# One norm and one block layer of the first half moved ahead in a macaron block, with more unread transposes in TensorE's waits

### Which function is being tuned?

```python
def ffn(x):                        # gated, ternary weights, 128 -> 512 -> 128
    h = silu(tlin(x, w1_w, w1_s)) * tlin(x, w2_w, w2_s)
    h = gelu(tlin(h, h1_w, h1_s))
    h = gelu(tlin(h, h2_w, h2_s))
    return tlin(h, w3_w, w3_s)     # tlin(x, w, s) = (x @ w.T) * s

def attention_block(x):            # 16 heads of 64, phi(x) = elu(x) + 1
    x = x + linear_attention(layernorm(x) * ln1_g + ln1_b)   # causal; Wq, Wk, Wv, Wo
    h = layernorm(x) * ln2_g + ln2_b
    return x + gelu(h @ Wf1) @ Wf2

x = x + 0.5 * ffn(layernorm(x))                 # units A and B
x = x + attention_block(layernorm(x))           # norms aA, aB, fL, fR; layers F1, F2
x = x + 0.5 * ffn(layernorm(x))                 # units L and R, norms tL, tR
```

### What was edited?

It moves work of half L in the lists of three engines and adds transposes that nothing reads.

- TensorE computes F2 of L (`block_last`) before the outputs of chunk 3 instead of after them, and transposes its result (`back`) before the outputs' own transposes; the norm `tL` is transposed before `rows(1)` instead of after it.
- VectorE splits the odd parts of F1 (`low_hidden`) between the two masks of chunk 3, adds F2's result and takes the statistics of `tL` right after the division, ahead of `out_low`, and makes the low part of `tL` before `y(1)`.
- The residual on GpSimd waits for the scaled norm of its half instead of for `y`.
- Unread transposes: 38 instead of 20 ahead of the first norm; 10 new ones ahead of the projection, 2 instead of 6 ahead of the gates of L, and 6, 12 and 7 new ones ahead of the norm `fR`, of F1 of R and of H2 of L.

```diff
@@ -305,21 +305,22 @@
                 banks_ = [turn() for _ in range(5)]
                 place(("rows", 0), banks_.pop(2), "y", 0)
                 place_keys_values(n + 1, banks_)
+            if last_chunk:
+                place_last("F2", "L")
             place_outputs(n)
+            if last_chunk:
+                place_back("F2", "L", turn())
             if n == 2:
                 place_norm("fL", turn())
             if n in (1, 2):
                 place_keys_t(n + 1)
-            if last_chunk:
-                place_last("F2", "L")
             for j in range(2):
                 place(("OT", n, j), turn(), "out_lo", (n, j))
             if n == 2:
                 place_hidden("F1", "L")
-        place_back("F2", "L", turn())
         place(("proj", 1), turn(), "proj_rows", 1)
+        place_norm("tL", 6)
         place(("rows", 1), turn(), "y", 1)
-        place_norm("tL", 6)
         place_first("L")
         place_norm("fR", 7)
         place_hidden("F1", "R")
@@ -836,31 +837,36 @@
                         keys_values(n + 1, "V")
                     if not last_chunk:
                         state_step(n, 1)
+                    if last_chunk:
+                        block_last("L")
                     outputs(n)
+                    if last_chunk:
+                        back("F2", "L")
                     if n == 2:
                         norm("fL")
                     if n in (1, 2):
                         keys_t(n + 1)
-                    if last_chunk:
-                        block_last("L")
                     outputs_t(n)
                     if n == 2:
                         block_first("L")
-                back("F2", "L")
+                unread(10, ("proj", 1))
                 projection(1)
+                norm("tL")
                 rows(1)
-                norm("tL")
-
-
-                unread(6, ("g", "L", 0))
+
+
+                unread(2, ("g", "L", 0))
                 first("L", terms)
+                unread(6, ("T", "fR"))
                 norm("fR")
+                unread(12, ("F1", "R", 0))
                 block_first("R")
                 hidden_layer("H1", "L", terms, (0,))
                 hidden_layer("H1", "L", terms, (1, 2))
                 block_last("R")
                 hidden_layer("H1", "L", terms, (3,))
                 back("F2", "R")
+                unread(7, ("H2", "L", 0))
                 hidden_layer("H2", "L", terms, (0,))
                 norm("tR")
                 hidden_layer("H2", "L", terms, (1,))
@@ -876,7 +882,7 @@
                 back("W3", "R")
 
             pe.wait_ge(*done("ident", "ident"))
-            unread(20, ("T", "A"))
+            unread(38, ("T", "A"))
             norm("A")
             unread(8, ("g", "A", 0))
 
@@ -1272,8 +1278,8 @@
                         ins = nc.vector.tensor_copy(to, src)
                     ins.then_inc(*step("values_dve", (n, 1)))
 
-            def masked(n):
-                for h in range(2):
+            def masked(n, hs):
+                for h in hs:
                     dve.wait_ge(*done("pe_scores", ("S", n, h)))
                     for m in (1, 0):
                         if m == 0:
@@ -1369,7 +1375,10 @@
             keys_values(1)
             for n in range(NCH):
                 last_chunk = n + 1 == NCH
-                masked(n)
+                masked(n, (0,))
+                if last_chunk:
+                    low_hidden("F1", "L")
+                masked(n, (1,))
                 if n == 0:
                     dve.wait_ge(*done("root_aB", "once"))
                     scaled(y_tok, "aB", 1).then_inc(*step("block_in", "block_in"))
@@ -1380,18 +1389,17 @@
                     stats("fL")
                     keys_values(n + 1)
                     normalise("fL")
+                divided(n)
                 if last_chunk:
-                    low_hidden("F1", "L")
-                divided(n)
+                    added("F2", "L")
+                    stats("tL")
                 if n == 2:
                     norm_low("fL")
                 out_low(n)
-            added("F2", "L")
-            stats("tL")
             normalise("tL")
+            norm_low("tL")
             y(1)
             stats("fR")
-            norm_low("tL")
             gated_by_tanh("L", (0,))
             normalise("fR")
             gated_by_tanh("L", (1,))
@@ -1455,7 +1463,8 @@
             def residual(h):
 
                 own = slice(2 * h, 2 * h + 2)
-                pool.wait_ge(*done("y", h))
+
+                pool.wait_ge(*done("xn_fR" if h else "xn_fL", "xn"))
                 nc.gpsimd.tensor_tensor(x_tok[1][:, own, :], y_tok[:, own, :], x_tok[1][:, own, :], ALU.add).then_inc(*step("block_residual", h))
 
             pool.wait_ge(*done("power", "power"))
```

### What does the profiler show before the change?

How to read it: one execution, slowest core, us unless ns; L and a number is a source line. 1 busy time by engine, 2 the same in 40 slices (tenths; PEclk the granted TensorE clock), 3 DMA queues, 4 the chain that set the end, 5 groups by cost and what they waited for, 6 DMA issues and landing times.

```text
span 185.0 us, 4080 instructions; the slowest of 8 cores (182.6 to 185.0 us)
## 1 busy us (share of the span) xinstructions
PE 163.8 (88%) x1592; PEld 137.6 (74%) x1592; DVE 128.7 (70%) x274; ACT 119.3 (64%) x236; POOL 65.8 (36%) x65
## 2 busy tenths in 40 slices
PE   6499999999997989999997999998788669788981
PEld 6388777888775868787786988987787649678970
DVE  0978999999477789749688858389666595357210
ACT  3158779697957596859994484398612439376761
POOL 2524699999348205064000000030301325314330
PEclk9999999999999999999999999999999978999999
DMA  5899900000000000001564217013000000000101
GB/s 107 228 317 327 322 10 0 0 2 0 0 4 0 0 0 5 0 0 28 129 126 88 42 29 152 0 31 88 4 4 0 0 0 0 0 4 0 31 1 32
DMA packets 7059, 9.75 MB, mean 53 GB/s; under 512 B 896, under 2 KB 4480, under 8 KB 7040
## 3 DMA queue, kind: packets, MB, share of 16 engines
q1 hardware_dynamic: 7040, 9.48, 19.7%
HBM read 6.04 MB, written 0.26 MB: 34 GB/s over the span
## 4 chain that ended last, share of the span: by engine, by line
PE 63%; DVE 19%; ACT 7%; issue 4%; DMA 2%; POOL 2%; POOLq 0%; ACTq 0%
PE banks L642 20%; PE banks L595 14%; PE banks L609 8%; PE banks L588 5%; PE banks L703 5%; PE banks L746 4%; PE banks L783 3%; DVE ot L1298 3%; DMA x_tok<-in_x_prefix 2%; PE banks L764 2%; DVE xn L1138 2%; DVE kt L1260 1%; DVE gateLR L1227 1%; ACT vs L993 1%; DVE nh L1154 1%
## 5 line engine op out<-in xcount | busy, mean ns | idle before, releaser
L1446 POOL TENSOR_TENSOR alB<-fullAB,ahB 128x512 fp32r<-128x512 f32 x12 | 18.4, 1550 | 6.2 <-ACT ahB L953 4.5
L1446 POOL TENSOR_TENSOR alA<-fullAB,ahA 128x512 fp32r<-128x512 f32 x10 | 17.7, 1788 | 4.7 <-DVE ahA L1218 2.8
L966 ACT ACTIVATE ee<-banks 128x512 f32<-128x512 f32 x24 | 14.7, 612 | 7.2 <-PE banks L595 5.1
L952 ACT ACTIVATE fullAB<-banks,sc 128x512 f32<-128x512 f32 x16 | 11.1, 692 | 6.4 <-PE banks L642 6.4
L993 ACT COPY vs<-banks 64x520 f32<-64x520 f32 x16 | 9.4, 590 | 7.5 <-PE banks L703 7.3
L595 PE MATMUL banks<-wah,nh 128*128 128x512 f32 x32 | 13.2, 414 | 1.1 <-DVE nl L1156 1.1
L1260 DVE SCALAR_TENSOR_TENSOR kt<-ee,rr 128x512 f32<-128x512 f32 x16 | 10.6, 688 | 4.7 <-ACT rr L968 4.7
L703 PEld LDWEIGHTS banks<-vt,kt 64*64 64x64 f32 (+1 forms) x352 | 11.8, 135 | 2.4 <-issue 1.8
L703 PE MATMUL banks<-vt,kt 64*64 64x65 f32 (+1 forms) x352 | 13.1, 221 | 0.3 <-ACT vs L993 0.3
L1434 POOL TENSOR_TENSOR root_fL<-spread_fL,power 128x2 f32<-128x2 f32 x1 | 1.1, 1095 | 34.4 <-DVE spread_fL L1132 34.4
L642 PE MATMUL banks<-ahB,wh 128*128 128x512 f32 x32 | 12.9, 404 | 0.0
(11 more groups left out here) (211 smaller groups left out, 506.4 us busy)
## 6 DMA issues: line engine op xcount, KB each, us to landing
vs<-vt SPq DMA_DIRECT2D x16, 130.0 KB, 2.4
w_raw<-in_ternary SPq DMA_DIRECT2D x4, 512.0 KB, 8.9
a_raw<-in_attn SPq DMA_DIRECT2D x4, 512.0 KB, 13.4
w_raw<-in_ternary SPq DMA_DIRECT2D x3, 256.0 KB, 5.8
qo<-qf SPq DMA_DIRECT2D x3, 256.0 KB, 3.5
f_raw<-in_plain SPq DMA_DIRECT2D x1, 512.0 KB, 14.8
x_tok<-in_x_prefix SPq DMA_DIRECT2D x1, 256.0 KB, 3.9
x_tok<-in_x_own SPq DMA_DIRECT2D x1, 256.0 KB, 5.0
```

What stands on the lines that cost most here:

```text
L952: nc.scalar.activation(kept_full(job), src, ACT.Gelu, **scale).then_inc(*step("gelu_full", job))
L966: nc.scalar.activation(ee[k % NE][:, :], bank(job), ACT.Exp).then_inc(*step("exp", job))
L1446: nc.gpsimd.tensor_tensor(al[U][dst(kind)][:, m, :], kept_full(job), ah[U][dst(kind)][:, m, :].bitcast(F32), ALU.subtract).then_inc(*step( ...
```

### What were the times without the change?

| | |
|---|---|
| time, median of 3 runs | 187.3 us |
| the profiled execution: its own time, its span | 187.1 us, 185.0 us |
| busy share of the span: PE, DVE, ACT, POOL | 88%, 70%, 64%, 36% |
| granted TensorE clock from 148 to 150, 150 to 152, 152 to 154, 154 to 156 us | 1.00, 0.66, 0.50, 0.99 |
| TensorE busy in 132 to 136 us, 140 to 144, 144 to 148 | 2.41, 3.17, 3.02 of 4 us |

### Did it help?

New time over old: 0.9849, so faster.

The kernel after takes 184.51 us (median; 184.32 to 184.76) against 187.34 us for the kernel before on the same chip: a ratio of 0.9849, 95% interval 0.9820 to 0.9878, or 2.8 us. The profiled execution took 184.76 us with a span of 182.7 us. Now and then an execution is slower as a whole, with a lower clock on some cores (189.51 us among those of the kernel before); the ratios leave such executions out.

A forecast was written before the change was run, and what follows sets the result against it. No single engine was taken as full: chains across TensorE, VectorE and ScalarE set the order, with TensorE slow at two places. 187.3 - 1.5 - 1.2 = 184.6 us, 184.8 with new collisions; 183.0 to 186.8 held 8 times in 10.

The forecast's parts named there:

- the start: Before the first norm and first matmuls: TensorE's speed rises during the 38 transposes, saving 1.8 us, of which 1.5 is kept.
- the middle: From F2 of L's new place on: the earlier low part of tL and F1 of R's clock together gain 1.2 us.
- The norm tL: Its low part on VectorE no longer waits for rows and y, ending near 145.1 instead of 146.2, about 1 us gained.
- What took part of the start back: Of the start's 1.8 us only 1.5 is kept, because VectorE is nearly full from 18 to 46 us.
- The projection later: VectorE masks 0.75 us later and takes 1.3 us of statistics first, so the projection starts some 0.3 us later.
- The clock in the middle: F1 of R takes 2.90 us at the lower clock against 1.61; transposes should hold the clock; counted within 1.2 us.
- The side on which the kernel would have been slower: No speed rise in the 38 transposes, first norm 1.4 us late, projection 0.3 us later without gain: 189 us; slower: 0.04.

### Why the prediction held, and which of its steps did not

184.8 us was forecast and 184.51 measured, with a gain of 2.5 against 2.8 us. The sum held better than its terms, and in part by luck. It was read from one core, number 3, which had drawn the slowest start and a fall of the clock in the middle and so set the time. Between that core and the latest core of the kernel after, the start (from the first norm to H1) gained 1.44 us and the middle (from F1 of L to F2 of R) 1.19, against 1.5 and 1.2 in the forecast; in the mean over the eight cores it was 0.70 and 0.94.

The main cause has three parts. The norm tL ahead of the projection's rows takes 1.55 us off the path of every core, from the projection to the gates of L (5.86 to 4.31 us); with it alone put back this stretch took 5.86 us again, and the ratio to the kernel before went from 0.985 to 0.992, 1.3 us. The unread transposes in the middle keep TensorE at its upper clock level; without them the ratio was 0.994, 1.7 us lost, because single cores fall to the lower level and the slowest core is the time. The 38 transposes at the start fill TensorE's wait for the first norm, so that every core is at the upper level from the norm on, 0.8 us in the mean of the cores and up to 1.6 on one. These do not add up to the 2.8 us: the slowest core of an execution draws the one or the other fall of the clock, and F2's early place and the six transposes ahead of norm fR give 0.7 and 0.24 us back.

- **The start: right in sign, mis-sized, and with only one of two reasons.** The step said that the speed rises while the 38 transposes run, ahead of the norm, and that this saves 1.8 us, of which 1.5 remain. It does rise in them: they follow one another at 0.213 us at first, and at 0.109 from a moment between 4.6 and 7.7 us on, depending on the core. On the core that was slowest before, the stretch from the first norm to the second went from 6.70 to 5.04 us, 1.7; but in the mean over the eight cores it was 0.9, as the others had taken 5.03 to 6.19. Only that core first rose at 14 us. On six others TensorE reached the upper level with 20 transposes as well, then fell back behind its wait of 2.34 to 2.93 us for the norm, with a granted clock of 0.50 to 0.62 from 10 to 12 us. With 20 transposes put back the stretch spread from 5.03 to 6.88 us in the same three ways (six cores fell, one rose late, one did neither); with 38 it is 5.04 on all eight cores, the wait is at most 1.16 us, and none fell. The Trainium skill, "TensorE: Matmul & The Clock Gate", in "What's actually happening", says that the window over which the clock gate watches the engine is not reset when a kernel starts, so that the moment at which the clock rises varies. The traces agree in that the rise comes anywhere from 4.6 to 7.7 us on the eight equal cores of the kernel after.
- **What took part of the start back: the wrong holder.** The step gave 0.3 us back to VectorE's load later on. What took 0.2 back was sums over the weights on ScalarE, from which the kernel works out a flag that chooses its program: on core 2 the last of them ends at 21.29 us, and TensorE, whose matmul before started at 21.02 and would be followed 0.235 us later, starts the flag's product at 21.64; the stretch to H1 is 0.2 us longer on seven of eight cores.
- **The projection later: right in sign, mis-sized.** The step said 0.3 us, from VectorE's later masks and the statistics ahead of the outputs' low part. It is 0.7 on every core that had kept its clock before (11.8 against 12.5 us from F1 of L), and all of it stands there when the outputs start: 6.2 us after F1 of L before, 6.9 after, with 5.6 us from there to the projection in both. Two things end ahead of the outputs on core 2 of the kernel after, where they start at 134.17 us: VectorE's last mask at 133.71 (6.4 us after F1 of L, 5.6 before), and F2's twelve matmuls on TensorE, which need the low part that VectorE makes between the masks, start at 132.42 and end at 134.08. Which of the two holds the outputs no run separates. Behind them the statistics, which stand right ahead of the low part, take what F2 no longer costs. With F2 put back, the projection started after 11.8 us on five cores, but after 13.3 to 13.4 on three, whose granted clock fell to 0.50. The move is no gain by itself on a core that keeps its clock (from F1 of L to the gates of L 16.4 us with F2 put back, 16.9 in the kernel after); it shortens the wait ahead of the outputs.
- **The norm tL: right in kind, a little smaller.** The step had its low part end about 1.1 us sooner, the later projection included, as it no longer waits for rows and y. Projection to gates went from 5.86 to 4.31 us; with the projection's 0.7 taken off, 0.8 remain. Of the 1.55 us, 0.3 come with F2's early place: with F2 put back the stretch took 4.64.
- **The clock in the middle: right in kind, but read from one core.** The step took F1 of R at the lower clock, 2.90 against 1.61 us, as the usual case. Only three of eight cores fell there before, each 0.7 us slower from F1 to F2 of R (5.7 to 5.8 against 5.0 us). Without the transposes six of eight fell in the new order. One profile of each order suggests that the transposes are worth more in the new order than they would have been in the old one, as TensorE now waits in other places; they were not tried in the old one.
- **Missed: what the transposes cost.** The six ahead of norm fR come out of TensorE after the last gate matmul, and the norm waits for them: 5.03 instead of 4.79 us to F1 of R.
- **Missed: the changed wait on GpSimd.** The sum gave it nothing. With the residual waiting for y again, the scaling of norm fL took 1.08 instead of 0.61 us and that of norm fR 1.55 instead of 0.61, and the mean core ended 0.9 us later. In the kernel before only the first of the two collided; the new order, with y behind the norm's low part, would have made the second collide too. The Trainium skill, "SBUF — State Buffer", in "Who interferes with whom", says that a VectorE instruction with two inputs from SBUF and a GpSimd instruction that reads SBUF exclude one another, the later one waiting for the whole of the other; the scaling reads tokens and root from SBUF, and the longer durations agree.

The side on which the kernel would have been slower did not come: on the profiled slowest core the 38 transposes lasted 7.33 us, the last of them started at 8.63, the norm's tokens were ready at 8.71, and the norm started at 8.77.

Two of the eight cores took 0.6 us more than the others from H1 to F1 of L (103.8 and 103.9 against 103.2 us). On both, TensorE pauses near 93 us, for 0.39 and 0.66 us, in the midst of 29 attention matmuls that wait for nothing in the profile. The fourth transfer of the queue that the profile calls instruction (q8) starts some 2 us ahead of that pause, at 90.9 and 91.1 us; on the other six cores, which do not pause, it starts at 81 to 89 us. That a late load of instructions makes the pause would fit this, but was not tried, and in the kernel before that transfer starts at 88.6 to 92.6 us with no such pause. So the cause stays open.

### What carries over to other kernels?

Read a stretch on all cores before giving it a price: where equal cores differ, the time is that of the worst draw, and a change that takes the draw away gains more than the mean core shows. Order each engine's list by what the next matmuls need, and put statistics of another part behind it. When a reorder makes two engines' elementwise work meet, look whether one of them can wait until the other has read its operands; that can cost as much as the reorder gains.

### What did the runs show of the hardware that I had not expected?

- Up to the first rise the records show a granted clock of 1.00 even where TensorE is at the lower level: on core 3 of the kernel before the 512-column matmuls follow one another at 0.43 us up to 14 us and at 0.235 from there on, under 1.00 throughout. Until then only the durations tell the level. A fall behind that shows: 0.50 to 0.62 from 10 to 12 us on six other cores.
- Transposes of the identity raise the clock, and they keep it up by filling a wait: the 38 take 5.80 to 7.33 us on the eight cores and go from 0.213 to 0.109 us each on the way. With 38, TensorE idled at most 1.26 us ahead of the first norm, and none of the 40 cores of five profiles fell there; with 20 it idled 2.06 to 2.93 us, and twelve of 16 cores fell.
- After equal waits one core falls to half the clock and its neighbour does not: with F2 of L put back, two cores with TensorE busy for 2.41 of 4 us in 130 to 134 us, and with the same wait of 1.59 us in it, went on at 0.50 and at 1.00.
- A VectorE scaling of two instructions takes 0.61 us alone, 1.08 beside one GpSimd addition of 0.73 us and 1.55 beside two GpSimd instructions in a row.
